# A GRU layer by corrected parallel chunks: order of the evaluation and of the linear steps, no second decay, one block

## What was changed

In the evaluation TensorE takes the candidate of one group ahead of the update gate of the next, ScalarE the tanh ahead of the copy of the next `rh`, and VectorE takes the differences of `path` once, at the start. In a linear step TensorE takes the update products ahead of the candidate's. The second pass multiplies no `decay` (its correction reads that of the first pass). Both parts run in one block, and every engine's program goes from one into the other.

```diff
@@ build
         with ExitStack() as phase:
-            gru_phase(nc, phase, ctx, ins, kept)
+            recurrence = gru_phase(nc, phase, ctx, ins, kept)
         with ExitStack() as phase:
-            attention_phase(nc, phase, ctx, out, kept)
+            attention = attention_phase(nc, phase, ctx, out, kept)
+        loaded = ctx.enter_context(nc.semaphore("loaded"))
+        block = ctx.enter_context(nc.Block())
+        @block.sync
+        def _(sp):
+            recurrence.sync(sp)
+            sp.sem_inc(loaded, 1)
+            attention.sync(sp)
+        @block.gpsimd
+        def _(pool):
+            recurrence.pool(pool)
+            pool.wait_ge(loaded, 1)
+            attention.pool(pool)
...
@@ the phases
-    block = ctx.enter_context(nc.Block())
-    @block.sync
-    def _(sp):
+    def run_sync(sp):
...
@@ evaluate, ScalarE
                     A(quad(r_at, n), four_sums(r_bank, n), ACT.Sigmoid, scale=1 / WSCALE).then_inc(r4_set, 1)
+                if 1 <= n <= QUADS:
+                    act.wait_ge(c4_sum, n)
+                    A(quad(c_at, n - 1), four_sums(c_bank, n - 1), ACT.Tanh, scale=1 / WSCALE).then_inc(c4_set, 1)
+                if n < QUADS:
+                    act.wait_ge(rh4_set, n + 1)
+                    A(quad(rh_hi_at, n), rh_at[n % 2][:, :, :, :], ACT.Copy).then_inc(rh4_hi_set, 1)
+                if 1 <= n <= QUADS:
+                    act.wait_ge(c4_set, n)
+                    A(quad(by_c, n - 1), quad(c_at, n - 1), ACT.Square).then_inc(c_sq_set, 1)
+                if n < QUADS:
                     act.wait_ge(u4_sum, n + 1)
                     A(quad(u_not_at, n), four_sums(u_bank, n), ACT.Sigmoid, scale=-1 / WSCALE)
                     A(quad(u_at, n), four_sums(u_bank, n), ACT.Sigmoid, scale=1 / WSCALE).then_inc(u4_set, 1)
-                    act.wait_ge(rh4_set, n + 1)
-                    A(quad(rh_hi_at, n), rh_at[n % 2][:, :, :, :], ACT.Copy).then_inc(rh4_hi_set, 1)
-                if 1 <= n <= QUADS:
-                    act.wait_ge(c4_sum, n)
-                    A(quad(c_at, n - 1), four_sums(c_bank, n - 1), ACT.Tanh, scale=1 / WSCALE).then_inc(c4_set, 1)
-                    act.wait_ge(c4_set, n)
-                    A(quad(c_sq_at, n - 1), quad(c_at, n - 1), ACT.Square).then_inc(c_sq_set, 1)
...
@@ evaluate, VectorE
+            dve.wait_ge(path_set, 1 + STEPS)
+            dve.wait_ge(r4_set, 1)
...
+                if n == 0:
+                    for m in range(QUADS):
+                        V.tensor_tensor(quad(rest, m), quad(path, m), path[:, :, QUAD * m + 1:QUAD * (m + 1) + 1, :], ALU.subtract).then_inc(back_set, 1)
...
                     V.tensor_tensor(less_c[:, :, :, :], quad(path, m), quad(c_at, m), ALU.subtract).then_inc(less_set, 1)
-                    V.tensor_tensor(more_c[:, :, :, :], quad(c_at, m), after, ALU.subtract).then_inc(more_set, 1)
...
-                    V.tensor_tensor(u_less[:, :, :, :], quad(u_at, m), less_c[:, :, :, :], ALU.mult).then_inc(u_less_set, 1)
+                    dve.wait_ge(u4_set, n)
+                    V.scalar_tensor_tensor(out=u_less[:, :, :, :], in0=quad(u_at, m), scalar=1.0, in1=less_c[:, :, :, :], op0=ALU.subtract, op1=ALU.mult).then_inc(u_less_set, 1)
...
-                    V.tensor_tensor(rest[m % 2][:, :, :, :], u_less[:, :, :, :], more_c[:, :, :, :], ALU.add).then_inc(rest_set, 1)
-                    V.scalar_tensor_tensor(out=quad(by_u, m), in0=quad(u_at, m), scalar=1.0, in1=u_less[:, :, :, :], op0=ALU.subtract, op1=ALU.mult).then_inc(by_set, 1)
+                    V.tensor_tensor(quad(rest, m), u_less[:, :, :, :], quad(rest, m), ALU.add).then_inc(rest_set, 1)
+                    V.tensor_tensor(quad(by_u, m), quad(u_at, m), u_less[:, :, :, :], ALU.mult).then_inc(by_set, 1)
...
@@ correct, VectorE; and the two passes
-            dve.wait_ge(decay_set, STEPS - 1)
+            if not last:
+                dve.wait_ge(decay_set, STEPS - 1)
+                dve.sem_inc(decay_set, 1 - STEPS)
...
-            steps(starts[i], False, path_too=(i == 1))
+            steps(starts[i], False, with_decay=(i == 0), path_too=(i == 1))
@@ evaluate, TensorE
-                    four_products(r_bank, n, R, quad(path, n), (w_hi, w_lo)).then_inc(r4_sum, 1)
-                    four_inputs(u_bank, n, U)
-                    four_products(u_bank, n, U, quad(path, n), (w_hi, w_lo)).then_inc(u4_sum, 1)
+                    four_products(r_bank, n, R, quad(path, n), both).then_inc(r4_sum, 1)
                 if n:
-                    if n >= 3:
-                        pe.wait_ge(c4_set, n - 2)
-                    four_inputs(c_bank, n - 1, C)
                     pe.wait_ge(rh4_hi_set, n)
-                    four_products(c_bank, n - 1, C, quad(rh_hi_at, n - 1), (w_hi, w_lo))
+                    four_products(c_bank, n - 1, C, quad(rh_hi_at, n - 1), both)
                     pe.wait_ge(rh4_lo_set, n)
                     four_products(c_bank, n - 1, C, rh_lo_at[(n - 1) % 2][:, :, :, :], (w_hi,)).then_inc(c4_sum, 1)
+                if n < QUADS:
+                    if n >= 2:
+                        pe.wait_ge(u4_set, n - 1)
+                        pe.wait_ge(c4_set, n - 1)
+                    four_inputs(u_bank, n, U)
+                    four_products(u_bank, n, U, quad(path, n), both).then_inc(u4_sum, 1)
+                    four_inputs(c_bank, n, C)
@@ linear_pass, TensorE
                 take(ahead, 1)
+                pe.wait_ge(off_set, done + l + 1)
+                products(u_bank, l, U, off, (w_hi,), fresh).then_inc(off_u_sum, 1)
                 pe.wait_ge(off_rh_set, done + l + 1)
                 products(c_bank, l, C, off_rh, (w_hi,), fresh)
-                pe.wait_ge(off_set, done + l + 1)
-                products(u_bank, l, U, off, (w_hi,), fresh).then_inc(off_u_sum, 1)
                 pe.wait_ge(off_r_set, done + l + 1)
                 products(c_bank, l, C, off_r, (w_hi,)).then_inc(off_c_sum, 1)
```

More of the change, by code:

```diff
@@ L73, with __init__ @@
     pass
+class Programs:
+    def __init__(self, sync, pool, act, dve, pe):
+        self.sync, self.pool, self.act, self.dve, self.pe = sync, pool, act, dve, pe
 def build(nc, ins, out):
@@ L112, in build, with _ @@
         with ExitStack() as phase:
-            gru_phase(nc, phase, ctx, ins, kept)
+            recurrence = gru_phase(nc, phase, ctx, ins, kept)
         with ExitStack() as phase:
-            attention_phase(nc, phase, ctx, out, kept)
+            attention = attention_phase(nc, phase, ctx, out, kept)
[11 more added lines that the diff above has]
+            attention.pool(pool)
+        @block.scalar
+        def _(act):
+            recurrence.act(act)
+            act.wait_ge(loaded, 1)
+            attention.act(act)
+        @block.vector
+        def _(dve):
+            recurrence.dve(dve)
+            dve.wait_ge(loaded, 1)
+            attention.dve(dve)
+        @block.tensor
+        def _(pe):
+            recurrence.pe(pe)
+            pe.wait_ge(loaded, 1)
+            attention.pe(pe)
 def gru_phase(nc, ctx, sems, ins, kept):
@@ L185, in gru_phase @@
     r_at, u_at, c_at = sb("r_at", steps_wide), sb("u_at", steps_wide), sb("c_at", steps_wide)
-    u_not_at, c_sq_at, rh_hi_at = sb("u_not_at", steps_wide, F16), sb("c_sq_at", steps_wide, F16), sb("rh_hi_at", steps_wide, F16)
+    u_not_at, rh_hi_at = sb("u_not_at", steps_wide, F16), sb("rh_hi_at", steps_wide, F16)
     by_r, by_u, by_c = sb("by_r", steps_wide, F16), sb("by_u", steps_wide, F16), sb("by_c", steps_wide, F16)
@@ L189, in gru_phase @@
     rh_at, rh_lo_at = [sb(f"rh_at{i}", four) for i in range(2)], [sb(f"rh_lo_at{i}", four, F16) for i in range(2)]
-    less_c, more_c, u_less, rest = sb("less_c", four), sb("more_c", four), sb("u_less", four), [sb(f"rest{i}", four) for i in range(2)]
+    less_c, u_less, rest = sb("less_c", four), sb("u_less", four), sb("rest", steps_wide)
     banks = [ctx.enter_context(nc.psum_tensor(f"gru_bank{i}", [P, 512], F32)) for i in range(8)]
@@ L220, in gru_phase @@
         "r4_sum", "u4_sum", "c4_sum", "r4_set", "u4_set", "c4_set", "c_sq_set"))
-    rh4_set, rh4_hi_set, rh4_lo_set, less_set, more_set, u_less_set, rest_set, rest_up_set, by_set = (sem(name) for name in (
-        "rh4_set", "rh4_hi_set", "rh4_lo_set", "less_set", "more_set", "u_less_set", "rest_set", "rest_up_set", "by_set"))
+    rh4_set, rh4_hi_set, rh4_lo_set, less_set, back_set, u_less_set, rest_set, rest_up_set, by_set = (sem(name) for name in (
+        "rh4_set", "rh4_hi_set", "rh4_lo_set", "less_set", "back_set", "u_less_set", "rest_set", "rest_up_set", "by_set"))
     off_start_set, off_sum, off_r_sum, off_u_sum, off_c_sum = (sem(name) for name in (
@@ L326, in _, with run_pool @@
         sp.wait_ge(late_in, LATE)
-    @block.gpsimd
-    def _(pool):
+    def run_pool(pool):
         G = nc.gpsimd
@@ L450, in _, with run_act @@
         until_settled(pool, "pool", history)
-    @block.scalar
-    def _(act):
+    def run_act(act):
         A = nc.scalar.activation
```

(43 more changed lines are left out.)

## The program it belongs to

```python
def step(h, xt):
    gi = sigmoid(concatenate([xt, h]) @ W + W_b)      # r and u, 256 each
    r, u = gi[:, :256], gi[:, 256:]
    c = tanh(concatenate([xt, r * h]) @ U + U_b)
    return u * h + (1 - u) * c
hs = scan(step, cond_1024, x)                         # 2 sequences, T = 1024, D = 256
x = x + attention(hs)      # 16 heads of 64 over 4 key heads, causal, linear position term
x = x + ffn(gated(x))      # 8 experts of rank 64, the best 2 taken
```

## The kernel as it stood

| | before |
|---|---|
| median of 3 runs (us) | 339.78 (338.41 to 341.26) |
| the profiled execution, its own time (us) | 341.76 |
| its span on the slowest core, core 4 (us) | 338.9 |
| spans of the 8 cores (us) | 332.9 to 338.9 |
| mean granted clock of the cores | 0.884 to 0.928 |
| busy: PE / DVE / ACT / POOL (us) | 257.6 / 240.1 / 168.5 / 117.0 |

### Profiler output for the unedited kernel

One profiled execution on the slowest core, in us unless ns is written; L12 is line 12 of the kernel. 1 busy time (PEld: TensorE's weight loads), 2 busy tenths in 40 slices (PEclk: granted clock), 3 DMA queues, 4 the chain that ended last, 5 costly groups with the idle time before them and its releaser, 6 DMA issues. The chain is left out here.

```text
span 338.9 us, 8085 instructions; the slowest of 8 cores (332.9 to 338.9 us)
## 1 busy us (share of the span) xinstructions
PE 257.6 (76%) x3143; PEld 179.2 (53%) x3143; DVE 240.1 (71%) x687; ACT 168.5 (50%) x471; POOL 117.0 (35%) x190
## 2 busy tenths in 40 slices
PE   2589578677978769943887788749797797897886
PEld 2434456555666646832766566525354444443575
DVE  3558687887788684779666676617869889685574
ACT  3636355566475453563111122215487587688631
POOL 3487985000000000000500255400346679787500
PEclk9979785998599796985799899989898989799999
DMA  5993000000000000000000000000000000000001
GB/s 121 299 284 93 1 4 2 2 2 3 0 5 3 2 0 2 2 0 1 2 2 2 3 3 2 2 8 0 0 2 0 2 0 1 2 1 0 2 2 31
DMA packets 7647, 7.54 MB, mean 22 GB/s; under 512 B 2358, under 2 KB 6134, under 8 KB 7606
## 3 DMA queue, kind: packets, MB, share of 16 engines
q1 hardware_dynamic: 6768, 6.20, 6.5%
q10 hardware_dynamic: 838, 0.79, 0.8%
HBM read 6.73 MB, written 0.26 MB: 21 GB/s over the span
## 5 line engine op out<-in xcount | busy, mean ns | idle before, releaser
L1291 POOL TENSOR_TENSOR probs_lo<-probs,probs_hi 128x512 f16<-128x512 f32 (+3 forms) x48 | 44.0, 924 | 42.3 <-ACT probs_hi L1352 41.0
L1420 DVE TENSOR_REDUCE peak<-att_bank 128x1 f32<-128x512 f32 (+3 forms) x48 | 25.4, 548 | 10.4 <-PE att_bank L1591 8.9
L557 ACT ACTIVATE off<-gru_bank 128x128 f16<-128x128 f32 x32 | 8.9, 277 | 46.1 <-PE gru_bank L1041 43.1
L1351 ACT ACTIVATE probs<-att_bank 128x512 f32<-128x512 f32 (+3 forms) x48 | 23.7, 494 | 12.9 <-PE att_bank L1618 8.4
L939 PE MATMUL gru_bank<-zeros,w_hi 128*128 128x64 f16 x378 | 25.8, 204 | 0.0
L932 PE MATMUL gru_bank<-rh_hi,w_hi 128*128 128x64 f16 x156 | 12.5, 208 | 16.2 <-DVE rh_hi L767 12.2
L1352 ACT ACTIVATE probs_hi<-att_bank 128x512 f16<-128x512 f32 (+3 forms) x48 | 23.6, 492 | 0.0
L932 PE MATMUL gru_bank<-t_hi,w_hi 128*128 128x64 f16 x312 | 17.8, 206 | 5.0 <-DVE t_hi L782 2.6
L1588 PE MATMUL att_bank<-k_a,q_a 67*128 67x512 f16 (+3 forms) x48 | 16.5, 355 | 6.1 <-DVE peak L1420 5.7
L573 ACT ACTIVATE gru_bank<-gru_bank 128x128 f32<-128x128 f32 x39 | 10.2, 262 | 20.9 <-PE gru_bank L932 20.9
L939 PEld LDWEIGHTS gru_bank<-zeros,w_hi 128*128 128x128 f16 x378 | 20.1, 106 | 0.5
(11 more groups left out here) (314 smaller groups left out, 874.0 us busy)
## 6 DMA issues: line engine op xcount, KB each, us to landing
xT<-in_xT SPq DMA_DIRECT2D x2, 512.0 KB, 7.1
wo_raw<-in_woT SPq DMA_DIRECT2D x2, 512.0 KB, 9.2
w_raw<-in_W ACTq DMA_DIRECT2D x1, 512.0 KB, 9.9
w_raw<-in_W SPq DMA_DIRECT2D x1, 512.0 KB, 11.5
wq_raw<-in_wqT SPq DMA_DIRECT2D x1, 512.0 KB, 10.3
w_raw<-in_w1T SPq DMA_DIRECT2D x1, 512.0 KB, 9.1
w_raw<-in_w2T SPq DMA_DIRECT2D x1, 512.0 KB, 11.0
w_raw<-in_U ACTq DMA_DIRECT2D x1, 256.0 KB, 12.5
```

The lines of the kernel that those rows point to most:

```text
L1291: G.tensor_tensor(tile_view(probs_lo[r], t), tile_view(probs[r], t), tile_view(probs_hi[r], t), ALU.subtract).then_inc(probs_split, 1)
L1351: A(tile_view(probs[r], t), tile, ACT.Exp, scale=SCORE_SCALE)
L1420: V.tensor_reduce(peak[:, c, g, qb:qb + 1], m_bank[turns.index(("max", i)) % 2][:, 0:max_width(i)], AX.X, ALU.max).then_inc(peak_done, 1)
```

## On the chip

The edit saved 2.5% of the run time.

The changed kernel takes 331.94 us (331.35 to 332.25, 4 runs) against 339.96 us of the kernel before, run beside it (4 runs): a ratio of 0.975, 95% interval 0.971 to 0.979, so 8.0 us less (7.0 to 10.0).

The account below looks back on a forecast made before the run. VectorE was taken as the evaluation's limit; each change was priced where its own wait ends. Terms of 5 + 3.2 + 2 + 0.7 gave 10.9 us less, so 329 us, 325 to 334, with 0.86 for faster by over 1%.

Parts of the forecast that it names:

- Evaluation, forecast 5 us: Evaluation, four steps at a time: tanh before the copy and one VectorE operation moved to the start save about 5 us.
- new short waits: Evaluation: waits expected from the new orders, for which the terms 3.3 + 1.2 + 1 were lowered to about 5 us.
- Linear step, forecast 3.2 us: Linear steps: update products first let `off_c` wait for its own sum alone, 0.1 us a step, 32 steps, 3.2 us.
- One block, forecast 2 us: Between the parts: TensorE stands 4.24 us; dropping the block's end saves 2 us, an estimate between nothing and 4.24.
- No second decay, forecast 0.7 us at most: Second pass: fifteen VectorE operations of 0.28 us go, nearly all hidden behind the next gate; 0.7 us at most return.
- The attention, forecast as unchanged: Attention part: left as it is, with no gain in the sum.
- The sum: Whole kernel: 5 + 3.2 + 2 + 0.7 = 10.9 us less.
- The rival: Linear passes: TensorE's lower clock adds about 0.3 us to each of 32 steps, about 339 us; no separate chance given.

## Review

### Why the prediction was nearly right, term by term

The main causes of the 8.0 us (ratio 0.975, 0.971 to 0.979) are the evaluation's new orders and the linear step's. The evaluation went from 31.66 to 25.89 us (mean of the cores), and with the old evaluation put back alone it took 31.51 us and the kernel 337.66 us, beside 341.74 for the kernel before (ratio 0.989). The two linear passes went from 58.46 to 55.04 us, and with the old order of the step put back alone they took 58.76 us and the kernel 337.53 us (ratio 0.988).

1. **Evaluation, forecast 5 us, measured 5.8: right, in its mechanism too.** The forecast said that ScalarE takes the candidate's tanh behind a copy that waits for VectorE, that VectorE therefore stands 1.18 us in each full group, and that one of nine operations can go to an idle stretch at the start. The period, forecast at about 5.0 us, went from 6.69 to 4.83 and 5.00. From `less_c`, the first operation on a group's candidate, in the first group to the end it went from 21.82 (160.37 less 138.55) to 17.36 us (154.28 less 136.92), 4.5 as summed; that the sum fits so well is luck in part, since the two full periods gave 3.6 where 3.3 was forecast and the last two 0.9 where 1.2 was. The first candidate, forecast about 1 us earlier, came 1.3 us earlier (8.54 us after the stretch's first product instead of 9.83, mean of the cores). The two slowest cores are 2.1 us apart there, 8.54 against 10.64, but the one before had been granted 0.73 of its clock up to that point and the one after 0.84; between cores at 0.82 and 0.84 it is 0.95 us. The half microsecond that the forecast took off its terms for new short waits was not needed. With the moved operation put back into the groups the evaluation took 27.55 us, so that operation is worth 1.7 us and the orders the rest.

2. **Linear step, forecast 3.2 us, measured 3.4: right.** The forecast said that of VectorE's two operations at the end of a step `off_c` waits behind `off_z`, which starts 0.21 us ahead of it, though the sum of `off_c` is there. With the update products first, `off_z` falls into the time in which TensorE makes that sum. A step went from 1.72 to 1.61 us, both at a granted clock of 1.00; 32 times 0.11 is 3.5 us.

3. **One block, forecast 2 us, measured 0.5: the step that failed.** The forecast read TensorE's 4.24 us without work ahead of the attention as the block's end in good part, and took half of it off without a row for that share. With the two blocks put back alone the gap between the last product of the linear passes and the attention's first was 7.66 us against 7.22. What fills most of it is the branch after the verdict, which jumps over the code of a whole further pass. With that code left out, read and branch kept, TensorE went on 1.38 us after the verdict instead of 4.56, the gap was 3.94 us and the kernel took 0.958 of the time before, instead of 0.975. ScalarE, in the same kernel with the long code, went on after 1.16 us: the engines do not wait alike, and the trace of before hid this, since the block's end made all start together (4.91 to 4.99 us after the verdict on the slowest core). The Trainium skill, "Runtime: NRT & Kernel Launch", section "Instruction fetch mechanics", says that a taken branch whose target lies outside the engine's fetched window has to wait for a transfer of its instructions. The runs agree: the two instruction queues carried 26 and 15 packets with the long code, 25 and 12 without, and the 8 GB/s moved in the gap went to 0; TensorE went on 1.43 to 1.60 us after the end of one such packet of 16 KB on each of the eight cores, and without the long code no such packet lay in the gap. That these bytes were the branch's target is not shown.

4. **No second decay, forecast 0.7 us at most, measured none.** The step of the pass is 2.03 us with and without it; VectorE now stands 0.18 us where it had multiplied. No run put the products back alone. The stretch ahead of the evaluation, 126.84 and 126.59 us, differs by less than single cores do (125.4 to 127.9 in the kernel before).

5. **The attention, forecast as unchanged: right** (112.36 and 112.43 us).

6. **The sum.** Forecast 10.9, by stretches 9.9 in the two profiled executions, by medians 8.0. Of the 2.9 us between forecast and medians, the block accounts for 1.5 and the decay for 0.7, less 0.8 and 0.2 that evaluation and linear passes gave over their forecast. The rest, 1.7 us, goes with the executions that were profiled: the one from which every duration was taken was 1.8 us above its kernel's median, and the one after 0.6 below. Which stretch holds those 1.8 us is open.

7. **The rival did not come.** The linear passes were to fall to TensorE's lower clock and give 10 us back. On the slowest core they were granted 0.97, before 0.94; on all eight 0.91 to 0.97, before 0.92 to 0.97.

### What to carry to other kernels

Idle time that a page books on a block's end may belong to what the slowest engine does just before it; look how each engine goes on by itself before pricing the barrier. When two operations of one engine wait for two sums of another, make first the sum whose consumer stands ahead in the queue. And an operation that ran in another engine's shadow gives nothing back when it goes, as the fifteen products of `decay` showed.

### What the runs showed of the hardware

- A branch over the code of a long pass cost TensorE 3.2 us (4.56 less 1.38 us after the verdict) and VectorE 3.1 us (4.73 less 1.60), and ScalarE, which jumps over a pass of its own, nothing (1.16 with either). TensorE went on 1.43 to 1.60 us after the end of a 16 KB packet of an instruction queue, on each of eight cores.
- That wait costs a second time: after 3.85 us without work TensorE was granted 0.50 of its clock (1.2 of 2.4 GHz) for the eight first products of the attention, which took 3.3 us (215.49 to 218.79); after 0.68 us it was granted 1.00, and they took 1.7 us (212.23 to 213.93).
- A read of a value and a branch with nothing to jump over cost TensorE 0.74 us (1.38 less 0.64 after the verdict).
